# Four attention layers in one kernel: the normed layer's scores from rounded parts in three passes, its squares summed from turned x, the context split in halves

## The chip, the cores and the metric

The kernel runs on one core of a Trainium2 chip. Its time is the device time of one execution in microseconds (us). TensorE does the matrix products and writes them to PSUM (8 banks of 512 float32 columns); VectorE, ScalarE and GpSimd do everything else. Each engine runs its own list of instructions in order, and semaphores tie the lists together. The profile calls the engines PE (PEld for its weight loads), DVE, ACT, POOL, and SP for the queue that starts most transfers.

## The reference

x is 4 batches of 512 rows by 128 columns, the context 4 batches of 77 keys by 256. Four cross-attention layers follow one another, each adding its output to x. Layers 0, 2 and 3 have 16 heads of 64 columns and a bias on four marked keys:

```
q, k, v = x @ Wq, ctx @ Wk, ctx @ Wv            # heads of 64
logits  = q.k / 8 + col_bias                    # -20 on marked keys where a mask is 0
x       = softmax(logits) @ v @ Wo + bo + x
```

Layer 1, the normed layer, has 16 heads of 8 columns on 4 key heads, and norms its rows first:

```
xn = x * rsqrt(mean(x*x) + 1e-5) * norm_w
x  = x + softmax((xn @ wq).k / sqrt(8)) @ v @ wo
```

All in float32.

## The kernel before, in words

The 2048 rows of x are 16 tiles of 128 rows, four to a batch; x is kept turned (channels on partitions, `xT`). A tile's scores are 16 heads times 77 keys = 1232 columns in PSUM banks 0 to 2. Steps are named by layer and number: `scores1.15` is the scores of layer 1, tile 15.

For each tile, `scores` (TensorE) is followed by `shift` on DVE (L907: in layers 0, 2 and 3 the bias is added, L915; then the maximum of each head, L918, and its subtraction in two parts, L928), `exp` on ACT (L784), `sum` on DVE (L932: the sums, L935, and their reciprocal, L937), the scaling on POOL (L1025), two `turn` steps on TensorE that transpose the probabilities (L610) and the copies of those by ACT (L768). After four tiles `out` (layer 1: `o` and `proj`) multiplies them with the values, and `residual` (DVE, L939) adds the batch to `xT`. The next layer's scores of a batch wait for that batch's residual alone, so layers overlap.

The scores of one tile can't start before `shift` of the tile before has read the banks (`pe.wait_ge(s_shift, ...)`, L579 and L605).

Large-layer scores are float32 products in three passes of rounded parts (L606: hi by hi, hi by lo, lo by hi; a "hi" is the value rounded to fp32r, a "lo" the rest). In layers 0, 2 and 3 `k`, `m` and `v` prepare a layer on TensorE: `k` (L485) is the keys, `m` (L501) the keys times Wq, with the rounding (ACT) and the rest (DVE, L894 to L905) behind each. They, the turns and some others share three pairs of PSUM banks, two once scores run (`free_banks`, L221 to L229); a step can write a pair when the last one's reader is done (`take`, L433).

The normed layer's scores (`group_scores`, L574) are plain float32 products of `queries` (x times wq, `query`, L567, copied by ACT, L806) with blocks of keys that POOL spreads out (L978). Heads 0 to 7 use rows 0 to 63 of the array, heads 8 to 15 rows 64 to 127, four products to a tile; the fourth waits for the first because both write bank 1 (L585). The profile shows each float32 product as two records. For the norm, ACT squares a batch of xT (L803), TensorE multiplies the squares with a column of ones (`sums`, L692), and POOL makes the factors from the sums (L1017), which `exp` applies.

At the start TensorE multiplies zeros to no purpose (`keep_warm`, L430), once in each of three places: while the marked keys are found, before the context is turned, and behind that (`turn_ctx`, L465, which turns the context's two halves of 128 channels into two banks; ACT rounds both in one instruction, L717, and DVE takes the rest in one, L891). `k0.0` waits for all of it (L489).

What sets the order of all this is written out: four lists of steps (`TENSOR_ORDER` and so on, L111 to L191), one for each engine; nothing is reordered at run time.

## Time and profile before

| | us |
|---|---|
| median of 3 runs (lowest to highest) | 412.25 (411.67 to 413.46) |
| the profiled execution's own time | 411.71 |
| its span, first to last instruction | 409.8 |

| engine | busy, us | share of the span |
|---|---|---|
| TensorE products (PE) | 399.5 | 97% |
| TensorE weight loads (PEld) | 304.1 | 74% |
| VectorE (DVE) | 351.0 | 86% |
| ScalarE (ACT) | 248.1 | 61% |
| GpSimd (POOL) | 218.1 | 53% |

A busy time is the length of the union of an engine's instructions as recorded. The ends of products are modelled and overlap the start of the next, so a short wait of TensorE can lie hidden in its busy time. The granted clock of TensorE is 1.00 in every stretch of the span. Terms used below: a row "<- PE ps L607" names what an idle engine waited for.

### The profile page before, as it was taken

The page shows a single profiled execution, that of the slowest core. Times are in us where ns is not written, and L with a number is a line of the kernel's source. Part 1 is how long each engine was busy: PE and PEld are TensorE (multiplying, and loading weights), DVE is VectorE, ACT ScalarE, POOL GpSimd, SP SyncE. Part 2 cuts the span into 40 slices and gives each one's busy share as a digit, 9 for nine tenths or more (in the row PEclk, how much of TensorE's full clock was granted, in tenths as well). Part 3 has the DMA queues.
Part 4 walks back from the last instruction along what each step waited for, and adds up shares of the span by engine and source line. Part 5 has one row for each costly group of instructions (what it writes and reads, how often), then busy time and mean ns, then how long its engine had stood idle before and what let it go on. Part 6 is the DMA issues. An engine that isn't in the chain of part 4 may idle for free.

```text
span 409.8 us, 7095 instructions
## 1 busy us (share of the span) xinstructions
PE 399.5 (97%) x2828; PEld 304.1 (74%) x2828; DVE 351.0 (86%) x450; ACT 248.1 (61%) x401; POOL 218.1 (53%) x177
## 2 busy tenths in 40 slices
PE   8989999999999999998999999999999999999997
PEld 4878876767555656674886877877589769999997
DVE  5869999999989999997899999999578997999650
ACT  4756683655455568657769766555655745753352
POOL 1633499544846464646567528445635642654440
DMA  8331110000000000021210010101110000000000
GB/s 273 118 91 41 54 51 2 0 2 1 2 0 0 2 0 2 26 53 53 77 53 2 2 52 2 51 2 52 50 28 2 0 2 2 14 13 14 26 14 27
DMA packets 8680, 12.85 MB, mean 31 GB/s; under 512 B 942, under 2 KB 3451, under 8 KB 8648
## 3 DMA queue, kind: packets, MB, share of 16 engines
q1 hardware_dynamic: 8472, 12.02, 9.7%
q8 instruction: 23, 0.38, 0.4%
q10 hardware_dynamic: 176, 0.39, 0.3%
q14 instruction: 9, 0.07, 0.1%
HBM read 11.35 MB, written 1.05 MB: 30 GB/s over the span
## 4 chain that ended last, share of the span: by engine, by line
PE 88%; DVE 7%; ACT 3%; issue 1%; DMA 1%; DVEq 0%
PE ps L607 20%; PE ps L658 16%; PE ps L618 15%; PE ps L482 10%; PE ps L678 9%; PE ps L586 4%; PE ps L510 3%; DVE mx L918 2%; DVE prob L928 2%; PE ps L562 2%; PE ps L636 2%; ACT pT L776 2%; PE ps L528 1%; DVE tot L935 1%; PE ps L643 1%; PE ps L431 1%
## 5 line engine op out<-in xcount | busy, mean ns | idle before, releaser
L928 DVE TENSOR_TENSOR prob<-ps,mx 128x539 f32<-128x539 f32 (+1 forms) x128 | 96.3, 795 | 6.4
L918 DVE TENSOR_REDUCE mx<-ps 128x16 f32<-128x1232 f32 x64 | 92.0, 1438 | 3.0 <-PE ps L586 1.2
L776 ACT COPY pT<-ps 128x512 f32<-128x512 f32 x128 | 68.7, 591 | 38.8 <-PE ps L618 37.9
L1045 POOL TENSOR_TENSOR prob<-prob,rec 128x1024 f32<-128x1024 f32 x48 | 91.7, 1911 | 0.0
L935 DVE TENSOR_REDUCE tot<-prob 128x16 f32<-128x1232 f32 x64 | 91.1, 1424 | 0.1
L792 ACT ACTIVATE prob<-prob 128x1232 f32<-128x1232 f32 x48 | 59.2, 1240 | 31.4 <-DVE prob L928 31.2
L658 PE MATMUL ps<-pT,vw 128*128 128x512 f32 (+1 forms) x160 | 76.2, 598 | 0.0
L618 PEld LDWEIGHTS ps<-vectors_sb,prob 128*128 128x128 f32 (+1 forms) x544 | 60.6, 140 | 17.8 <-issue 14.7
L618 PE MATMUL ps<-vectors_sb,prob 128*128 128x128 f32 (+1 forms) x544 | 71.4, 274 | 0.9 <-ACT pT L776 0.6
L1043 POOL TENSOR_TENSOR rest<-prob,rec 128x208 f32<-128x208 f32 x48 | 26.5, 551 | 85.4 <-DVE rec L937 84.0
L970 POOL TENSOR_TENSOR w_lo<-w_sb,w_hi 128x512 fp32r<-128x512 f32 (+1 forms) x28 | 35.0, 1258 | 44.9 <-ACT w_hi L712 34.7
L607 PE MATMUL ps<-m_hi,xT_hi 128*128 128x512 f32 x144 | 57.1, 396 | 1.8 <-DVE prob L928 1.8
L1029 POOL TENSOR_TENSOR prob<-prob,rec 128x1232 f32<-128x1232 f32 x16 | 36.0, 2250 | 31.3 <-DVE rec L937 31.2
L607 PE MATMUL ps<-m_hi,xT_lo 128*128 128x512 f32 x144 | 51.2, 355 | 0.0
L607 PE MATMUL ps<-m_lo,xT_hi 128*128 128x512 f32 x144 | 51.1, 355 | 0.0
L782 ACT COPY pT<-ps 104x256 f32<-104x256 f32 x64 | 24.0, 376 | 32.0 <-PE ps L618 32.0
L658 PEld LDWEIGHTS ps<-pT,vw 128*128 128x128 f32 (+1 forms) x160 | 27.3, 191 | 21.0 <-issue 20.8
L678 PE MATMUL ps<-vw,pT 128*128 128x128 f32 (+1 forms) x320 | 38.4, 275 | 0.0
L678 PEld LDWEIGHTS ps<-vw,pT 128*128 128x128 f32 (+1 forms) x320 | 37.0, 192 | 0.0
L607 PEld LDWEIGHTS ps<-m_hi,xT_hi 128*128 128x128 f32 x144 | 27.1, 188 | 12.1 <-DVE prob L928 5.1
L482 PE MATMUL ps<-ctx_hi,w_hi 128*128 128x308 f32 x100 | 32.1, 321 | 0.5 <-ACT pT L776 0.5
L607 PEld LDWEIGHTS ps<-m_lo,xT_hi 128*128 128x128 f32 x144 | 27.2, 189 | 5.7 <-issue 1.6
(113 smaller groups left out, 573.0 us busy)
## 6 DMA issues: line engine op xcount, KB each, us to landing
w_sb<-in_w SPq DMA_DIRECT2D x36, 256.0 KB, 2.6
xT<-in_x SPq DMA_DIRECT2D x4, 256.0 KB, 5.5
out_x<-out_sb SPq DMA_DIRECT2D x7, 128.0 KB, 1.8
ctx_sb<-in_ctx ACTq DMA_DIRECT2D x1, 308.0 KB
w_sb<-in_w SPq DMA_DIRECT2D x2, 128.0 KB, 2.1
vectors_sb<-in_vectors SPq DMA_DIRECT2D x1, 205.5 KB, 4.8
out_x<-out_sb SPq DMA_DIRECT2D x2, 64.0 KB, 1.5
pT<-in_ranks ACTq DMA_DIRECT2D x1, 70.1 KB
```

Source lines behind the costliest of these rows:

```text
L482: mm = nc.tensor.matmul(ps[:, bank + u, 0:BK], part, context, start=(n == 0), stop=(n == len(passes) - 1))
L607: mm = nc.tensor.matmul(ps[:, bank, 0:n], x_, m_[:, at:at + n], start=(step == 0), stop=(step == 2))
L618: mm = nc.tensor.transpose(ps[0:rows, bank + c // 4, c % 4 * P:(c % 4 + 1) * P], source[:, at:at + rows], ident_sb)
L658: mm = nc.tensor.matmul(ps[:, OUT_BANK], vw[0:rows, b, c], pT[0:rows, b % 2, c], start=(c == 0), stop=(c == NCHUNK - 1))
L678: mm = nc.tensor.matmul(ps[:, out_bank(l, g), (t - first) * C:(t - first + 1) * C], pT[0:rows, b % 2, c, j * P:(j + 1) * P], vw[0:rows, b, c],
L776: last = nc.scalar.copy(to[:, 4 * i:4 * i + 4], ps[:, bank + i].rearrange("p (c n) -> p c n", n=P))
L792: nc.scalar.activation(prob[:, t % RING], prob[:, t % RING], ACT.Exp, scale=scale).then_inc(s_exp, 1)
L918: nc.vector.tensor_reduce(mx[:, t % RING], by_heads, AX.X, ALU.max).then_inc(s_max, 1)
L928: nc.vector.tensor_tensor(by_head(prob[:, t % RING])[:, heads], by_heads[:, heads], mx[:, t % RING, heads].unsqueeze(2).to_broadcast([P, n ...
L935: nc.vector.tensor_reduce(tot[:, t % RING], by_head(prob[:, t % RING]), AX.X, ALU.add).then_inc(s_sum, 1)
L1029: nc.gpsimd.tensor_tensor(by_head(prob[:, t % RING]), by_head(prob[:, t % RING]), rec[:, t % RING].unsqueeze(2).to_broadcast([P, HEADS, KE ...
L1045: nc.gpsimd.tensor_tensor(middle, middle, by_two.to_broadcast([P, PAIRS, 2, HALF]), ALU.mult).then_inc(s_prob, 1)
```

## The change

**The normed layer's scores.** `queries` is gone. `newx` of layer 0 leaves its rounded part in `xT_hi` (ACT) and its rest in `xT_lo` (a new DVE step `newx`, `split_queries`, one for each batch). The keys get a rest too: a new DVE step `k1.0` takes it from PSUM, 308 columns, and a new POOL step `lows` spreads it out for each batch, 616 columns, into the part of `vw` that the normed layer doesn't use. A tile's scores are now twelve fp32r products: for each half three passes over 512 columns and three over 104. The halves lie at columns 0 and 920 of the three banks, and `shift` subtracts eight heads and eight, where it took seven and nine.

**The sums of squares.** ACT squares no xT any more. `sums` turns four tiles of xT (four transposes), and ACT squares each of them out of PSUM and sums it in the same instruction (four instructions of 128 columns in place of one of 512 and one of 4).

**The context.** ACT and DVE split its halves in two instructions each, `k0.0`'s first group waits pass by pass, and the order of passes is hi by hi, lo by hi, hi by lo.

**Idle products.** 512 columns twice at the start (once before), 512 before the context is turned, 128 behind it (512 before).

**Order and memory.** All four lists are rewritten. On TensorE, `vw1.0` and `out0.18` now come behind `scores1.0`, `newx0.0` and `newx0.1` just ahead of it; `turn1.22` comes behind `scores1.15`; `k2.3` stands among the `m2` steps; `v2.0` comes behind `scores2.0` and `turn1.25` ahead of it; `out2.22` and `out2.23` come behind `scores3.0`. On DVE, `sum1.12` comes behind `shift1.15`, between `m2.2` and `k2.3`. `group_out` has two buffers for four.

The diff, cut to its core:

```diff
+
+NORMED_HALF = HK // 2
+NORMED_AT = (0, 3 * 512 - NORMED_HALF)
...
-        key_copies, xsq = spare[:, 0:BK], spare[:, BK:BK + SEQ]
+        key_copies, xsq = kT_hi[:, 0], spare[:, BK:BK + SEQ]
+        key_lows = spare[:, 2 * BK + SEQ:3 * BK + SEQ]
+        lows = lent("lows", [P, BATCH, NCHUNK, C], F32R)
+        group_lows = lows[:, :, NCHUNK // 2:].rearrange("p b c n -> p b (c n)")[:, :, 0:2 * GK]
...
-            def keep_warm(n):
-                for _ in range(n):
-                    nc.tensor.matmul(ps[:, OUT_BANK], xsq[:, 0:P], xsq, start=True, stop=True)
+            def keep_warm(*columns):
+                for n in columns:
+                    nc.tensor.matmul(ps[:, OUT_BANK, 0:n], xsq[:, 0:P], xsq[:, 0:n], start=True, stop=True)
...
-            keep_warm(1)
+            keep_warm(512, 512)
...
-            keep_warm(1)
+            keep_warm(512)
...
+                keep_warm(128)
+
+            def wait_context(n):
+
+                if n == 0:
+                    pe.wait_ge(s_half_hi, 1)
+                elif n == 2:
+                    pe.wait_ge(s_half_lo, 1)
+                elif n == 3:
+                    pe.wait_ge(s_act, BY_ACT["ctx", 0, 0, 0])
+                elif n == 5:
+                    pe.wait_ge(s_dve, BY_DVE["ctx", 0, 0, 0])
+
+            def context_product(bank, l, name, p, u, first=False):
                 hi, lo = halves(w_hi, l, name, p), halves(w_lo, l, name, p)
                 at = slice(u * P, (u + 1) * P)
                 passes = [(part[:, kc, at], context[:, kc])
-                          for kc in range(KC) for part, context in ((hi, ctx_hi), (hi, ctx_lo), (lo, ctx_hi))]
+                          for kc in range(KC) for part, context in ((hi, ctx_hi), (lo, ctx_hi), (hi, ctx_lo))]
                 for n, (part, context) in enumerate(passes):
+                    if first:
+                        wait_context(n)
                     mm = nc.tensor.matmul(ps[:, bank + u, 0:BK], part, context, start=(n == 0), stop=(n == len(passes) - 1))
...
             def group_scores(l, t):
                 b, j = t // TPB, t % TPB
                 if j == 0:
-                    pe.wait_ge(s_act, BY_ACT["newx", l - 1, b, 0])
+                    pe.wait_ge(s_dve, BY_DVE["newx", l - 1, b, 0])
                     pe.wait_ge(s_blocks, 1)
+                    pe.wait_ge(s_lows, b + 1)
                 pe.wait_ge(s_shift, 2 * (l * TILES + t))
-
-                for step, (half, at, n) in enumerate(((0, 512, 104), (1, 1024, 208), (0, 0, 512), (1, 616, 408))):
+                cols = slice(j * P, (j + 1) * P)
+                keys, low_keys = group_keys[place(b) // 2][:, place(b) % 2], group_lows[:, b]
+
+
+                passes = ((xT_hi, keys), (xT_hi, low_keys), (xT_lo, keys))
+                rest_of_half = 2 * GK - 512
+
+                def product(half, step, bank, to, at, n):
                     rows = slice(HDIM * half, HDIM * half + HDIM)
-                    keys = group_keys[place(b) // 2][rows, place(b) % 2, at - 2 * GK * half:at - 2 * GK * half + n]
-                    if step == 3:
-                        pe.wait_ge(s_first, t + 1)
-                    mm = nc.tensor.matmul(ps[:, at // 512, at % 512:at % 512 + n], queries[rows, b, j * P:(j + 1) * P],
-                                          keys, start=True, stop=True)
-                    if step == 0:
-                        mm.then_inc(s_first, 1)
+                    x_, keys_ = passes[step]
+                    return nc.tensor.matmul(ps[:, bank, to:to + n], x_[rows, b, cols], keys_[rows, at:at + n],
+                                            start=(step == 0), stop=(step == 2))
+
+                product(0, 0, 1, 0, 512, rest_of_half)
+                product(1, 0, 2, 0, rest_of_half, 512)
+                product(0, 1, 1, 0, 512, rest_of_half)
+                product(0, 2, 1, 0, 512, rest_of_half).then_inc(s_first, 1)
+                product(0, 0, 0, 0, 0, 512)
+                product(1, 1, 2, 0, rest_of_half, 512)
+                product(0, 1, 0, 0, 0, 512)
+                product(1, 2, 2, 0, rest_of_half, 512)
+                product(0, 2, 0, 0, 0, 512).then_inc(s_half_scores, 1)
+                pe.wait_ge(s_first, t + 1)
+                for step in range(3):
+                    mm = product(1, step, 1, 512 - rest_of_half, 0, rest_of_half)
                 mm.then_inc(s_scores, 1)
...
                 bank = take("sums", l, g)
-                pe.wait_ge(s_xsq, g + 1)
+                pe.wait_ge(s_resid, nth("residual", l - 1, g))
                 for j in range(TPB):
-                    mm = nc.tensor.matmul(ps[:, bank, j:j + 1], xsq[:, j * P:(j + 1) * P], ones[:], start=True, stop=True)
+                    mm = nc.tensor.transpose(ps[:, bank, j * C:(j + 1) * C], xT[:, g, j * P:(j + 1) * P], ident_sb)
                 mm.then_inc(s_full, 1)
...
-                act.wait_ge(s_full, FULL["ctx", l, 0, 0])
-                nc.scalar.copy(ctx_hi[:], ps[:, bank:bank + 2, 0:BK]).then_inc(s_act, 1)
+                for kc in range(KC):
+                    act.wait_ge(s_full, FULL["ctx", l, 0, 0] - 1 + kc)
...
                 if l == NORMED - 1:
-                    if g >= 1:
-                        act.wait_ge(s_full, FULL["sums", NORMED, g - 1, 0])
-                    nc.scalar.activation(xsq, xT[:, g], ACT.Square).then_inc(s_xsq, 1)
                     bank = slot_banks("newx", l, g)
                     act.wait_ge(s_full, FULL["newx", l, g, 0])
-                    nc.scalar.copy(queries[:, g], ps[:, bank]).then_inc(s_act, 1)
+                    nc.scalar.copy(xT_hi[:, g], ps[:, bank]).then_inc(s_act, 1)
                     return
...
                 bank = slot_banks("sums", l, g)
                 act.wait_ge(s_full, FULL["sums", l, g, 0])
-                nc.scalar.copy(sumsq[:, TPB * g:TPB * (g + 1)], ps[:, bank, 0:TPB]).then_inc(s_act, 1)
+                for j in range(TPB):
+                    last = nc.scalar.activation(ps[:, bank, j * C:(j + 1) * C], ps[:, bank, j * C:(j + 1) * C], ACT.Square,
+                                                accum_out=sumsq[:, TPB * g + j:TPB * g + j + 1])
+                last.then_inc(s_act, 1)
 
...
                 bank = slot_banks("ctx", l, 0)
-                dve.wait_ge(s_act, BY_ACT["ctx", l, 0, 0])
-                nc.vector.tensor_tensor(ctx_lo[:], ps[:, bank:bank + 2, 0:BK], ctx_hi[:].bitcast(F32), ALU.subtract
-                                        ).then_inc(s_dve, 1)
+                for kc in range(KC):
+                    if kc == 0:
+                        dve.wait_ge(s_half_hi, 1)
+                    else:
...
                 dve.wait_ge(s_act, BY_ACT["k", l, p, 0])
+                if l == NORMED:
+                    nc.vector.tensor_tensor(key_lows, ps[:, bank, 0:BK], key_copies.bitcast(F32), ALU.subtract).then_inc(s_dve, 1)
+                    return
...
+            def split_queries(l, b):
+                bank = slot_banks("newx", l, b)
+                dve.wait_ge(s_act, BY_ACT["newx", l, b, 0])
+                nc.vector.tensor_tensor(xT_lo[:, b], ps[:, bank], xT_hi[:, b].bitcast(F32), ALU.subtract).then_inc(s_dve, 1)
...
                     dve.wait_ge(s_biased, nth("shift", l, t) - (TILES if l > NORMED else 0))
-                nc.vector.tensor_reduce(mx[:, t % RING], by_heads, AX.X, ALU.max).then_inc(s_max, 1)
+                halves = [by_heads[:, 0:FIRST_HEADS], by_heads[:, FIRST_HEADS:]]
+                if l == NORMED:
+                    dve.wait_ge(s_half_scores, t + 1)
+                    halves = [by_head(score_banks[:, at:at + NORMED_HALF]) for at in NORMED_AT]
+                    by_heads = bass.AP(score_banks.tensor, score_banks.offset, [
+                        score_banks.ap[0], (NORMED_AT[1], 2), (KEYS, HEADS // 2), (1, KEYS)])
+                    to = mx[:, t % RING].rearrange("p (a h) -> p a h", a=2)
+                else:
+                    to = mx[:, t % RING]
...
-                for heads in (slice(0, FIRST_HEADS), slice(FIRST_HEADS, HEADS)):
+                first = HEADS // 2 if l == NORMED else FIRST_HEADS
+                for scores_, heads in zip(halves, (slice(0, first), slice(first, HEADS))):
                     number = heads.stop - heads.start
-                    nc.vector.tensor_tensor(by_head(prob[:, t % RING])[:, heads], by_heads[:, heads],
+                    nc.vector.tensor_tensor(by_head(prob[:, t % RING])[:, heads], scores_,
...
+            def low_blocks(l, b):
+
+                if b == 0:
+                    pool.wait_ge(s_dve, BY_DVE["k", l, 0, 0])
+                pool.wait_ge(s_resid, nth("residual", l - 1, b))
+                wide = [P, 2 * GROUP_HEADS, KEYS]
+                copies = key_lows[:, place(b) * KEYS:(place(b) + 1) * KEYS]
+                nc.gpsimd.tensor_tensor(group_lows[:, b].rearrange("p (h k) -> p h k", k=KEYS),
+                                        copies.unsqueeze(1).to_broadcast(wide),
+                                        head_of_two.unsqueeze(2).to_broadcast(wide), ALU.mult).then_inc(s_lows, 1)
+
```

## Rows read from the trace of the kernel before

**Rows 1.** the page: busy time of each engine, share of the span, instructions

```profile
PE 399.5 (97%) x2828; PEld 304.1 (74%) x2828; DVE 351.0 (86%) x450; ACT 248.1 (61%) x401; POOL 218.1 (53%) x177
```

**Rows 2.** stages: us, busy PE, PEld, DVE, ACT, POOL (instructions), clock, DMA, GB/s

```profile
9.30:24.30 15.00, 14.30 (x110) 12.12 (x110) 12.90 (x19) 11.90 (x20) 7.09 (x6) 1.00 0.45 134
24.30:107.30 83.00, 79.76 (x555) 60.35 (x553) 75.84 (x95) 49.55 (x80) 51.27 (x44) 1.00 0.08 25
107.30:182.00 74.70, 74.33 (x438) 45.99 (x437) 71.22 (x81) 47.88 (x81) 42.28 (x27) 1.00 0.02 6
182.00:197.60 15.60, 14.53 (x115) 9.28 (x115) 11.44 (x15) 10.99 (x18) 6.29 (x5) 1.00 0.26 79
197.60:298.60 101.00, 100.18 (x696) 74.34 (x694) 91.34 (x116) 65.76 (x106) 59.95 (x47) 1.00 0.11 32
298.60:409.80 111.20, 108.89 (x910) 98.29 (x908) 83.84 (x110) 57.73 (x94) 50.38 (x42) 1.00 0.05 13
```

**Rows 3.** DVE's waits from 26.2 to 182: us in total, times, longest

```profile
DVE ps L915 <- PE ps L607: 4.8, 5, 2.1
DVE mx L918 <- PE ps L586: 1.2, 3, 0.5
```

**Rows 4.** DVE by line: busy us, mean ns of one, idle before

```profile
L928 DVE TENSOR_TENSOR prob<-ps,mx 128x539 f32<-128x539 f32 (+1 forms) x128 | 96.3, 795 | 6.4
L918 DVE TENSOR_REDUCE mx<-ps 128x16 f32<-128x1232 f32 x64 | 92.0, 1438 | 3.0 <-PE ps L586 1.2
L935 DVE TENSOR_REDUCE tot<-prob 128x16 f32<-128x1232 f32 x64 | 91.1, 1424 | 0.1
L905 DVE TENSOR_TENSOR m_lo<-ps,m_hi 128x616 fp32r<-128x616 f32 x24 | 18.2, 794 | 7.8 <-ACT m_hi L742 7.6
...
L937 DVE RECIPROCAL rec<-tot 128x16 f32<-128x16 f32 x64 | 16.2, 253 | 2.2
```

**Rows 5.** timeline of TensorE from 161.4: start, length, line

```profile
161.61 1.47 PE L586 MATMUL ps<-m_first,queries 64*128 64x104 f32 x8
163.01 1.19 PE L618 MATMUL ps<-vectors_sb,prob 128*104 128x128 f32 x9
```

**Rows 6.** timeline of TensorE, rounded products of 512 and 208 columns

```profile
262.05 0.39 PE L607 MATMUL ps<-m_lo,xT_hi 128*128 128x512 f32 x1
262.28 0.40 PE L607 MATMUL ps<-m_hi,xT_lo 128*128 128x512 f32 x1
...
263.30 0.28 PE L607 MATMUL ps<-m_lo,xT_hi 128*128 128x208 f32 x1
263.42 0.27 PE L607 MATMUL ps<-m_hi,xT_lo 128*128 128x208 f32 x1
```

**Rows 7.** timeline of TensorE, pairs of 64-row products of 308 columns

```profile
284.53 0.30 PE L510 MATMUL ps<-kT_lo,w_hi 64*128 64x308 f32 x2
284.67 0.30 PE L510 MATMUL ps<-kT_hi,w_lo 64*128 64x308 f32 x2
```

**Rows 8.** TensorE's products and loads by line and shape: busy us, mean ns

```profile
L696 PE MATMUL ps<-ones,values_or_spare 128*128 128x1 f32 x32 | 4.0, 246 | 0.0
...
L689 PE MATMUL ps<-vectors_sb,xT 128*128 128x128 f32 x16 | 2.4, 273 | 0.0
...
L510 PEld LDWEIGHTS ps<-kT_hi,w_hi 64*128 64x128 f32 x48 | 4.5, 183 | 10.3 <-DVE m_lo L905 7.2 <-DVE kT_lo L897 2.0 <-issue 1.1
```

**Rows 9.** timeline of the start: idle products, context

```profile
1.44 2.08 PE L431 MATMUL ps<-values_or_spare 128*128 128x512 f32 x2 [1.44 <-DVE values_or_spare L839]
...
7.27 2.00 PE L431 MATMUL ps<-values_or_spare 128*128 128x512 f32 x2
7.52 0.67 ACT L717 CAST ctx_hi<-ps 128x616 fp32r<-128x616 f32 x1 [0.56 <-PE ps L472]
...
8.29 0.80 DVE L891 TENSOR_TENSOR ctx_lo<-ps,ctx_hi 128x616 fp32r<-128x616 f32 x1 [1.26 <-ACT ctx_hi L717]
```

**Rows 10.** DVE's waits from 182 to 198

```profile
DVE m_lo L905 <- ACT m_hi L742: 3.3, 4, 0.8
```

More of the change, by code:

```diff
@@ new lines @@
+out0.4 out0.5 scores0.9 turn0.10 turn0.11 turn0.12 turn0.13 scores0.10 out0.6 out0.7 turn0.14 turn0.15 scores0.11
+out0.8 out0.9 out0.10 turn0.16 scores0.12 turn0.17 sums1.0 out0.11 turn0.18 scores0.13 turn0.19 out0.12 out0.13
+out0.14 scores0.14 turn0.20 turn0.21 out0.15 turn0.22 turn0.23 scores0.15 turn0.24 turn0.25 out0.16 newx0.0 newx0.1
+out0.17 scores1.0 sums1.1 out0.18 out0.19 scores1.1 turn0.26 turn0.27 out0.20 out0.21 turn0.28 turn0.29 scores1.2
+out0.22 out0.23 turn0.30 scores1.3 turn0.31 turn1.0 out0.24 out0.25 out0.26 scores1.4 turn1.1 turn1.2 out0.27
@@ L278, in build @@
         inv = sb("inv", [P, TILES])
+        group_out = lent("group_out", [P, 2, SEQ])
         ctx_sb = sb("ctx_sb", [KEYS, BATCH, CTX])
@@ L642, in project @@
                 pe.wait_ge(s_kept, b + 1)
-                nc.tensor.matmul(ps[:, bank], wo_normed, group_out[:, b], start=True, stop=True).then_inc(s_full, 1)
+                nc.tensor.matmul(ps[:, bank], wo_normed, group_out[:, b % 2], start=True, stop=True).then_inc(s_full, 1)
             def output(l, n):
```

184 lines of the change are left out of this document (90 added, 94 removed).

## The prediction, made before the kernel ran

> **What bounds the kernel now.** I first read the busy times [rows 1]: TensorE 97%, VectorE (DVE) 86%, nothing else over 61%. An average can't tell which of the two bounds a stage, so next the stages [rows 2], cut where the first product starts (9.3) and where scores0.0, scores1.0, scores1.15, scores2.0 and scores3.0 start. From 24.3 to 182.0 DVE is busy 75.84 + 71.22 = 147.1 of 157.7 us. Of the 10.6 left, [rows 3] puts down 4.8 + 1.2 = 6.0 to waits for scores; 2.1 of that is the wait ahead of the first tile. The other 4.6 over 32 tiles is 0.14 a tile, the handing over between dependent instructions. So the reader is to see that DVE has next to nothing to spare there: about 6.0 - 2.1 = 3.9 us. A normed tile costs it 1.44 + 2 x 0.795 + 1.42 + 0.25 = 4.70 us [rows 4], and 15 tiles take 74.7 us, 4.98 each [rows 2]; residuals and layer 2's keys fill most of the rest. From 197.6 on TensorE is busy 100.18 of 101.0 and 108.89 of 111.2 us, and DVE has room [rows 2].
>
> TensorE is just as full between 107.3 and 182.0 by its busy time, 74.33 of 74.70 us, but its weight loads fill only 45.99 of it, 62% [rows 2]. Taken at its word the busy time would hand every microsecond of product that is saved to the clock. The Trainium skill (Trainium Kernel Development and Optimization, section Performance Expectations) calls matmul busy time a bad metric, since matmuls are pipelined, and weight loads' busy share a good one. By the first the saving worked out below comes off the time, by the second none of it does while DVE is full. I go with DVE's account, which needs neither.
>
> **The change, part by part.**
>
> *Products of the normed layer.* Today a tile's scores hold TensorE 163.01 - 161.61 = 1.40 us [rows 5]. After it each half has three rounded products of 512 columns and three of 104. One of 512 follows the last after 0.23, one of 208 after 0.12 [rows 6]. Pairs of 64-row products, one on each half of the array, follow each other after 0.14 for 308 columns, the same 0.45 ns a column [rows 7], so the halves do run beside each other. The trace has no rounded product of 104 columns: between 0.05 (the same rate) and 0.12 (as for 208). That bounds a tile by 3 x 0.23 + 3 x 0.05 = 0.84 and 3 x 0.23 + 3 x 0.12 = 1.05; nearest is the 208 row, so 1.05, and 16 x 0.35 = 5.6 us of TensorE go (0 to 9).
>
> Against this stands the Trainium skill (TensorE: Matmul & The Clock Gate, section Part 3, on what overlaps): a weight load overlaps a running matmul only when its row group is another. The passes of one half change weights within one row group, so each product would wait for its load. The pairs of [rows 7] change weights at each step of 0.14 and run at the plain column rate, so the trace disagrees. What it would do here is the last rival.
>
> *Sums.* Eight records per batch, 4.0 us in all, give way to four transposes, which cost 2.4 for the 16 of another step [rows 8]: 1.6 us of TensorE go (0 to 2). Together 7.2 us. On ACT one square of a batch and a small copy become four squares with sums. ACT is idle 74.7 - 47.9 = 26.8 us of that stage [rows 2], and it works some tiles ahead of the factors' use, so I cost it nothing; without that cover four instructions at no more than the 0.67 of a 616-column one [rows 9] are 2.7 us a batch.
>
> *DVE.* The queries' rest is a new subtraction of 512 columns out of PSUM per batch: the same on 616 takes 0.79 [rows 4], so 0.66 in proportion and 0.79 at most; I take 0.67, four times 2.7. The keys' rest, half of 616 columns, is 0.4. Nothing on DVE goes: the maximum and the subtraction read as many columns as before. So +3.1 us (to 3.6), all in the stage where DVE is full. Behind the queries' rest waits the first scores of its batch; on DVE at least one more sum or shift lies between the two, so it adds no wait beyond its length. If ACT is late with the rounded part, DVE stands up to 0.8 each time, as it does for another rounded part [rows 10].
>
> *POOL.* Four spreads of 616 columns; POOL is idle 32.4 us of the stage [rows 2], so nothing; if its list runs late, a batch's first scores wait for one instruction, 42.28/27 = 1.6 us on average there. The two buffers of `group_out` are free two batches before: nothing.
>
> *Start.* Rounding (0.67) and rest (0.80) of the context run one behind the other, and the first product follows at 9.3 [rows 9]. In halves the second half's pieces lie beside the first's passes, and the idle product behind (7.27, 2.00 long) is a quarter as wide. That is worth up to 0.67/2 + 0.80/2 + the waits between = 1.2. Against it the first idle product, 2.08 now [rows 9], is doubled: it runs to about 5.4 and holds up the products that find the marked keys, up to 1.2 late. Behind this DVE's list of 12.90 in 15.0 us [rows 2] leaves at most 2.1. I take -0.7 (-1.5 to +0.6).
>
> *Order.* sum1.12 (1.42 + 0.25) moves behind shift1.15: -1.7 before 182.0, +1.7 behind it. turn1.22 moves behind scores1.15: 8 x 0.15 = +1.2 for TensorE after 182.0 [rows 8]. v2.0 passes scores2.0 and out2.22 and out2.23 pass scores3.0; all stay between 182.0 and the end, where TensorE is full.
>
> *The sum.* scores1.15: start -0.7; DVE +3.1 - 1.7; the 1.2 of waits for the normed scores [rows 3] go, as those shrink by a quarter: -0.5 in all. From there TensorE's list sets the end: +1.2 for the turn, -0.35 for scores1.15 itself, and -0.5 for waits that its smaller load recovers (0 to -3). Total -0.15. The profiled execution took 411.71, with 1.9 us around its span of 409.8; so 411.5. The median of the runs is 412.25, 0.5 above that execution. The 7.2 us saved on TensorE are mostly spent waiting for DVE.
>
> **The rivals.**
>
> *TensorE's saving comes through.* DVE's waits go together: the 3.9 of [rows 3] and the 3.3 of [rows 10]. For it: TensorE is the busiest engine, and DVE's waits name it. Against: DVE takes 3.1 more. Time: beside the 1.2 already counted, 6.0 more go, 411.5 - 6.0 = 405.5; all of TensorE's 7.2 with the start would be 411.7 - 7.9 = 403.8.
>
> *Slower: the preparation of layer 2.* Between 182.0 and 197.6 `m2` runs on two pairs of banks, and DVE is busy 11.44 and waits 3.3 for ACT's rounded part, so 14.7 of 15.6 us [rows 2, 10]. After it sum1.12 (1.7) stands there between m2.2 and k2.3, and TensorE can't write m2.4 until k2.3's rest has freed its pair. If the waits for ACT stay, the stage takes 1.7 longer. v2.0, 1.7 long (12 x 0.14), no longer fills it and is due in layer 2, where TensorE has 0.8 to spare. 411.5 + 1.7 + 1.7 = 414.9. It decides once DVE's waits for ACT there don't fall below 3.3 - 1.7 = 1.6. For it: both engines are full; against: TensorE comes to the stage with less to do.
>
> *The passes don't overlap their loads.* Each of a half's six products adds its load of 0.18 [rows 8]: 0.84 + 6 x 0.18 = 1.92 a tile, 0.25 more than the 1.67 for which DVE works on the last tile's sums meanwhile. 16 x 0.25 = 4.0 on DVE's path: 411.5 + 4.0 = 415.5. Against it speak [rows 7].
>
> **How the numbers follow.** No change to speak of, 411.5 (409.5 to 413.5): 0.43. The saving comes through, at least half of it (404 to 409.5): 0.35. Layer 2's preparation, 413.5 to 416: 0.17. Loads in the way, 415.5: 0.05. The range for 8 in 10 is 405 to 415.5. A measurement of this kernel can tell 0.5%, 2.1 us: below 410.2 is faster, above 414.3 slower. Faster: 0.35 + 0.05 from the low side of the first case = 0.40. Slower: 0.05 and most of the third, 0.18. Within: 0.42.
>
> **What would show it.** A tile's twelve products in 0.9 to 1.1 us, beside a normed tile that still takes 4.9 or more; the new DVE steps at 0.67; DVE's waits for normed scores gone; TensorE's share falling between scores1.0 and scores1.15 by some 7 us; scores1.15 at 181 to 183 and scores2.0 at 196 to 199. I'd be wrong if scores1.15 came before 178 (DVE had room) or if the stage behind it took over 17 us.

## The result, and the profile after

| kernel | median, us | lowest to highest | runs |
|---|---|---|---|
| before, same calls | 412.07 | 411.5 to 413.85 | 9 |
| changed | 411.0 | 410.61 to 411.3 | 9 |
| changed, once more in a later call (before 411.63 there) | 411.44 | 410.65 to 412.42 | 12 |

The ratio to the kernel before is 0.9964 [0.9949, 0.9979], and 0.9987 [0.9973, 1.0001] the second time: 0.1 to 0.4% faster, inside the 0.5% that counts as no change. The forecast was 411.5. The profiled execution took 411.0, its span 409.2. A median from one call and one from another differ by some 0.5 us for the same kernel, so below the traces are compared too, and their starts taken out. The profiled execution of one experiment (the first of the two more forms of the start) ran at a granted clock of 0.755 and took 495 us; its trace is not used.

First the page of the changed kernel: busy times, then the chain of waits over the whole span by engine and by line.

```profile
PE 395.6 (97%) x2878; PEld 306.6 (75%) x2878; DVE 352.2 (86%) x456; ACT 251.5 (61%) x426; POOL 222.7 (54%) x180
...
PE 76%; DVE 19%; ACT 3%; issue 1%; DVEq 0%; ACTq 0%
```

TensorE lost 3.9 us of busy time against [rows 1], DVE gained 1.2. The span lost 0.6. The stages, cut at the same steps as [rows 2] (us, busy PE, PEld, DVE, ACT, POOL, clock, DMA, GB/s):

```profile
7.70:23.20 15.50, 14.89 (x111) 12.37 (x112) 12.84 (x21) 12.86 (x23) 5.15 (x4) 1.00 0.52 165
23.20:106.30 83.10, 79.56 (x543) 58.94 (x542) 76.57 (x97) 50.69 (x86) 56.65 (x48) 1.00 0.08 24
106.30:179.90 73.60, 70.85 (x483) 48.70 (x482) 70.51 (x82) 50.17 (x101) 43.38 (x30) 1.00 0.03 8
179.90:195.60 15.70, 13.61 (x116) 8.88 (x117) 13.01 (x17) 12.24 (x20) 6.56 (x5) 1.00 0.22 67
195.60:295.50 99.90, 99.17 (x700) 74.88 (x698) 90.90 (x115) 64.36 (x102) 57.83 (x45) 1.00 0.12 33
295.50:409.20 113.70, 111.30 (x917) 99.57 (x914) 84.93 (x111) 58.64 (x95) 52.70 (x44) 1.00 0.04 13
```

Read downwards: layers 0 and 1 start 1.1 earlier than before and the normed stage is 1.1 shorter. From scores1.15 on the kernel is longer by 1.4: the next stage is 0.1 longer, the one behind it 1.1 shorter, and the last, where `out2.22` and `out2.23` now stand, 2.5 longer.

The new steps by line (busy us, mean ns of one | idle before):

```profile
L955 DVE TENSOR_TENSOR xT_lo<-ps,xT_hi 128x512 fp32r<-128x512 f32 x4 | 2.7, 670 | 0.0
L940 DVE TENSOR_TENSOR values_or_spare<-ps,kT_hi 128x308 f32<-128x308 f32 x1 | 0.5, 470 | 0.0
...
L854 ACT ACTIVATE ps<-ps 128x128 f32<-128x128 f32 x16 | 4.3, 268 | 2.9 <-PE ps L731 2.9
L854 ACT ACTIVATION_READ_ACCUMULATOR ps<-ps 128x1 f32 x16 | 3.0, 188 | 0.0
```

And a normed tile's products on TensorE (start, length, line; to be held against [rows 5] and [rows 6]):

```profile
126.00 0.50 PE L609 MATMUL ps<-m_lo,xT_hi 64*128 64x104 f32 x2
126.15 0.27 PE L609 MATMUL ps<-lows,xT_hi 64*128 64x104 f32 x1
126.27 0.27 PE L609 MATMUL ps<-m_lo,xT_lo 64*128 64x104 f32 x1
126.34 0.39 PE L609 MATMUL ps<-lows,xT_hi 64*128 64x512 f32 x1
126.38 0.46 PE L609 MATMUL ps<-m_lo,xT_hi 64*128 64x512 f32 x1
126.57 0.39 PE L609 MATMUL ps<-m_lo,xT_lo 64*128 64x512 f32 x1
126.68 0.39 PE L609 MATMUL ps<-lows,xT_hi 64*128 64x512 f32 x1
...
126.91 0.39 PE L609 MATMUL ps<-m_lo,xT_lo 64*128 64x512 f32 x2
127.23 1.30 PE L652 MATMUL ps<-vectors_sb,prob 128*104 128x128 f32 x10
```

A tile holds TensorE 127.23 - 126.00 = 1.23 us, for 1.40 before. Half 0's three products of 104 columns start 0.15, 0.12 and 0.11 apart, and its three of 512 at 126.38, 126.68 and 126.91.

Which engine sets the normed stage? The view for that is the chain of waits cut to the stage, one line for each kernel. This one is of the kernel before, 107 to 182; it was not among the rows that the prediction used:

```profile
by line: PE ps L586 22.6%; PE ps L658 15.9%; PE ps L618 15.5%; DVE prob L928 8.0%; DVE mx L918 7.4%; PE ps L482 7.0%; DVE tot L935 5.4%; PE ps L636 5.1%; PE ps L572 2.5%; PE ps L696 2.4%; PE ps L643 2.3%; PE ps L546 1.6%; ACT pT L776 1.4%; 
```

and this one is of the changed kernel, same stretch:

```profile
by line: PE ps L609 22.1%; PE ps L652 17.5%; PE ps L692 10.6%; DVE prob L988 10.1%; DVE mx L977 9.6%; PE ps L670 7.8%; DVE tot L995 3.6%; PE ps L564 2.9%; PE ps L590 2.6%; PE ps L500 2.3%; ACT pT L812 2.2%; issue 2.1%; PE ps L731 1.6%; ACT 
```

TensorE's lines are three quarters of the first and over two thirds of the second, with the normed scores in front (22.6% and 22.1%). DVE's maximum, subtraction and sum make up 21% and 23%. DVE's new rest (L955) is not on it at all.

### The profile page after: what moved, and what is told of

Its sections match the earlier page's. It is cut to its first block, busy times and chain, and to the rows that moved or that the text cites. A ratio compares the mean times of both kernels' runs of the same rounds, so it can differ in the third digit from the quotient of the medians.

```text
span 409.2 us, 7253 instructions
## 1 busy us (share of the span) xinstructions
PE 395.6 (97%) x2878; PEld 306.6 (75%) x2878; DVE 352.2 (86%) x456; ACT 251.5 (61%) x426; POOL 222.7 (54%) x180
## 3 DMA queue, kind: packets, MB, share of 16 engines
HBM read 11.35 MB, written 1.05 MB: 30 GB/s over the span
## 4 chain that ended last, share of the span: by engine, by line
PE 76%; DVE 19%; ACT 3%; issue 1%; DVEq 0%; ACTq 0%
PE ps L641 16%; PE ps L652 14%; PE ps L692 11%; PE ps L712 9%; PE ps L500 8%; DVE mx L977 6%; DVE prob L988 6%; PE ps L609 4%; DVE tot L995 4%; PE ps L580 3%; PE ps L528 2%; PE ps L670 2%; PE ps L546 1%; PE ps L436 1%; ACT m_hi L778 1%
## 5 line engine op out<-in xcount | busy, mean ns | idle before, releaser
L988 DVE TENSOR_TENSOR prob<-ps,mx 128x539 f32<-128x539 f32 (+2 forms) x128 | 96.3, 795 | 7.8 <-PE ps L652 1.5
```

Of the source, the lines that this page charges most:

```text
L988: nc.vector.tensor_tensor(by_head(prob[:, t % RING])[:, heads], scores_, mx[:, t % RING, heads].unsqueeze(2).to_broadcast([P, number, KEYS ...
```

## The experiments

Six theories, A to F, were set against each other. A, the prediction's: DVE sets the time up to scores1.15, TensorE from there on. B: TensorE sets all of it, and what it saves comes off the time. C, D and F concern single steps. E came up after the first four runs: both lists are nearly full in the normed stage, TensorE's sets it, and DVE's lies a little below.

The table puts all runs whose traces are used side by side. The starts are those of TensorE's first product of each step in the profiled execution; "normed stretch" is scores0.0 to scores1.15 (layer 0 with it), "tail" is scores1.15 to the end of the last product.

| kernel | median, us | ratio to before | k0.0 | scores0.0 | normed stretch | tail |
|---|---|---|---|---|---|---|
| before | 411.63 to 412.07 | 1 | 9.32 | 24.30 | 157.69 | 225.51 |
| changed | 411.0 | 0.9964 [0.9949, 0.9979] | 7.65 | 23.17 | 156.70 | 226.93 |
| changed, again | 411.44 | 0.9987 [0.9973, 1.0001] | 8.35 | 23.87 | 156.74 | 226.96 |
| no rest | 411.55 | 0.9986 [0.9973, 0.9998] | 8.07 | 23.61 | 156.76 | 226.98 |
| one pass | 409.13 | 0.9933 [0.9911, 0.9955] | 7.37 | 22.90 | 155.07 | 226.65 |
| both | 407.50 | 0.9891 [0.9870, 0.9912] | 8.29 | 23.82 | 153.40 | 226.66 |
| TensorE heavier | 414.96 | 1.0070 [1.0054, 1.0087] | 8.15 | 23.68 | 160.00 | 227.17 |
| other order of products | 411.58 | 0.9992 [0.9981, 1.0003] | 7.34 | 22.87 | 157.09 | 226.99 |
| rests on POOL | 412.13 | 0.9999 [0.9988, 1.0010] | 8.11 | 23.64 | 157.53 | 226.95 |
| old order | 425.89 | 1.0328 [1.0299, 1.0357] | 7.79 | 23.97 | 172.18 | 225.46 |
| context whole | 412.11 | 0.9996 [0.9985, 1.0008] | 9.65 | 24.94 | 156.39 | 226.97 |
| idle as before | 412.35 | 1.0012 [1.0000, 1.0024] | 8.07 | 23.69 | 156.74 | 226.96 |
| idle 512 and 128 first | 411.01 | 0.9986 [0.9974, 0.9998] | 7.65 | 24.33 | 156.77 | 226.97 |

Two things are seen at once. The tail is rigid: with the new order it lies between 226.65 and 227.17 whatever happens ahead of it, so each microsecond won or lost before scores1.15 arrives at the end. And the normed stretch repeats to 0.1 us where nothing between scores0.0 and scores1.15 differs (156.70, 156.74, 156.74, 156.77), except that with the latest start (context whole) it is 0.3 shorter, 156.39. The start wanders by 1.0. Of the kernel before there is one profile.

**DVE's new rests taken away.** The step `newx` leaves DVE's list, and the scores wait for ACT's rounded part instead.

```diff
-                    pe.wait_ge(s_dve, BY_DVE["newx", l - 1, b, 0])
+                    pe.wait_ge(s_act, BY_ACT["newx", l - 1, b, 0])
```

> The changed kernel without DVE's new step newx (four subtractions of 670 ns, 2.7 us); the third pass reads what stood in xT_lo before, so the queries' rest is left out of the result, while TensorE issues the same products. Theory A (DVE sets the time up to scores1.15, and TensorE's list from there to the end): scores1.15 comes 2.4 to 3.0 earlier than the 179.87 of the changed kernel, and the end 1.5 to 3.0 earlier than its 411.0, so 408.0 to 409.5. Theory B (TensorE sets that stretch, DVE's wait is only named after it): scores1.15 within 0.5 of 179.9, time 410.5 to 411.3.

Measured 411.55, normed stretch 156.76 for 156.70: nothing, to 0.1 us. Theory A falls. DVE's waits from 23 to 183 tell where the 2.7 us went (us in total, times, longest), first in the changed kernel, then here:

```profile
DVE ps L965 <- PE ps L641: 4.3, 3, 2.2
DVE mx L977 <- PE ps L609: 0.7, 1, 0.7
DVE mx L977 <- issue: 0.2, 1, 0.2
```

```profile
DVE ps L965 <- PE ps L641: 4.3, 3, 2.2
DVE mx L977 <- PE ps L609: 1.9, 4, 0.7
DVE tot L995 <- ACT prob L828: 0.9, 2, 0.5
DVE prob L988 <- PE ps L652: 0.5, 1, 0.5
```

Without the rests DVE waits 7.6 us for 5.2: of the 2.7 us that it was spared it stands still for 2.4.

**One pass of three.** TensorE's list loses eight of a normed tile's twelve products.

```diff
-                for step in range(3):
-                    mm = product(1, step, 1, 512 - rest_of_half, 0, rest_of_half)
+                mm = product(1, 0, 1, 512 - rest_of_half, 0, rest_of_half)
```

> The changed kernel with the first of the three passes alone in the normed layer's scores: four products a tile for twelve; the products with the two rests are left out, and every step of DVE, ACT and POOL stays. A tile's products take some 0.45 to 0.6 us for 1.23, so TensorE has 16 x 0.63 to 0.78 = 10 to 12 us less to do. Theory A (DVE sets the time up to scores1.15): scores1.15 no more than 1.0 earlier than 179.87 (the 0.7 that DVE still waits for normed scores, and a little), TensorE idle 12 to 14 us between scores1.0 and scores1.15 for 2.75, time 410.0 to 411.0. Theory B (TensorE's saving comes off the time): scores1.15 8 to 12 earlier, time 399 to 403.

A tile took 0.59 to 0.80, so some 15 x 0.6 = 9 us left TensorE's list ahead of scores1.15. The stretch lost 1.63. Neither theory had that: B's 8 to 12 is far off, and A allowed 1.0. The chain of this kernel, 107 to 182, says who took over:

```profile
by line: DVE prob L981 32.1%; DVE mx L970 29.8%; DVE tot L988 25.3%; issue 5.7%; DVE xT L1007 3.5%; DVE xT_lo L948 2.4%; DVE kT_lo L935 1.0%; PE ps L609 0.9%; DVE rec L990 0.7%; DVEq L976 0.4%
```

Now all of it is DVE, and the rests (here L948) are on it. So DVE's list alone takes 155.07, 1.63 less than what TensorE's makes of the stretch. That is theory E.

**Both together.** The edits of the last two runs in one kernel.

```diff
-                product(0, 1, 1, 0, 512, rest_of_half)
-                product(0, 2, 1, 0, 512, rest_of_half).then_inc(s_first, 1)
...
-                    pe.wait_ge(s_dve, BY_DVE["newx", l - 1, b, 0])
+                    pe.wait_ge(s_act, BY_ACT["newx", l - 1, b, 0])
```

> The changed kernel with the first pass alone in the normed layer's scores (as in the run with one pass) and without the queries' rest on DVE (as in the run without that step): the products with the rests and the rests of the queries are left out. Theory E (TensorE's list and DVE's list up to scores1.15 are both without slack, so taking from one gives little and taking from both gives more): 405.8 to 407.6, that is 1.5 to 3.3 below the 409.13 of one pass, though the step's removal alone gave nothing. Theory F (the rests stand where DVE waits for something else than TensorE, ACT's exponentials or POOL, and are never on the path): 408.6 to 409.6.

407.50, stretch 153.40: the removal that was worth nothing in the full kernel is worth 155.07 - 153.40 = 1.67 once TensorE is out of the way. E holds, F falls. The new rests thus raised DVE's floor by 1.7 us, but the floor is not what the changed kernel stands on.

**TensorE heavier.** One product of 512 columns twice in each normed tile.

```diff
+                nc.tensor.matmul(ps[:, 0, 0:512], xT_hi[0:HDIM, b, cols], keys[0:HDIM, 0:512], start=True, stop=True)
                 product(0, 0, 0, 0, 0, 512)
```

> The changed kernel with one product of 512 columns issued twice in each normed tile, so that a tile's scores take 1.23 + 0.23 = 1.46 us, about the 1.40 of the kernel before; DVE, ACT and POOL as in the changed kernel. TensorE gets 16 x 0.23 = 3.7 us more in a stage where it was idle 2.75. Theory E (both lists without slack): scores1.15 2.0 to 3.7 later, time 413.0 to 414.7, so that what was saved on TensorE is what paid for the new steps. Theory A (DVE alone sets the stage): TensorE takes it from its idle time, scores1.15 at most 1.0 later, 411.0 to 412.0.

A tile took 1.46; 15 tiles ahead of scores1.15 add 15 x 0.23 = 3.45, and the stretch grew by 3.30. Nearly every microsecond put on TensorE comes out, though the stage shows it 2.75 us idle. Its stages from scores1.0 and from scores1.15:

```profile
106.80:183.70 76.90, 74.30 (x498) 48.73 (x497) 71.27 (x82) 49.91 (x101) 43.26 (x30) 1.00 0.02 7
183.70:199.70 16.00, 13.91 (x118) 8.96 (x118) 13.17 (x17) 12.55 (x20) 6.82 (x5) 1.00 0.25 73
```

The weight loads fill 48.73 of 76.90 us, 63%, TensorE's busy time 97%. The prediction weighed the Trainium skill's sentence (Trainium Kernel Development and Optimization, section Performance Expectations) that matmul busy time is a bad metric for how close a kernel is to roofline and weight loads' busy share a good one. Which engine sets a stage is another question: here the busy share pointed to that engine, and the load share did not.

**Another order of a tile's products.** Half 1's first product leads, and its second and third stand earlier.

```diff
-                product(0, 0, 1, 0, 512, rest_of_half)
                 product(1, 0, 2, 0, rest_of_half, 512)
+                product(0, 0, 1, 0, 512, rest_of_half)
                 product(0, 1, 1, 0, 512, rest_of_half)
+                product(1, 1, 2, 0, rest_of_half, 512)
                 product(0, 2, 1, 0, 512, rest_of_half).then_inc(s_first, 1)
                 product(0, 0, 0, 0, 0, 512)
-                product(1, 1, 2, 0, rest_of_half, 512)
-                product(0, 1, 0, 0, 0, 512)
                 product(1, 2, 2, 0, rest_of_half, 512)
+                product(0, 1, 0, 0, 0, 512)
```

> The changed kernel with the twelve products of a normed tile in another order: half 1's first product of 512 columns leads, and its second stands ahead of half 0's third product of 104, where it stood behind half 0's first of 512. In the changed kernel half 0 takes 0.15, 0.11, 0.11 for its products of 104, then 0.30 and 0.23 to the next of 512; the 0.30 is the place where both halves start one at a time. If it is the order that stretches it: a tile takes 1.14 to 1.18 for 1.23, and as TensorE's list sets the normed stage (3.3 us more there came out whole), 15 x 0.05 to 0.09 = 0.8 to 1.3 off scores1.15 and the end, 409.9 to 410.6. If each product costs its own least time in that row half whatever stands between: 1.23 again, 411.0 to 411.5.

A tile took 1.26 (median) for 1.23. The end of one tile's products:

```profile
126.77 0.39 PE L609 MATMUL ps<-m_lo,xT_lo 64*128 64x512 f32 x1
126.81 0.27 PE L609 MATMUL ps<-lows,xT_hi 64*128 64x104 f32 x1
126.92 0.27 PE L609 MATMUL ps<-m_lo,xT_lo 64*128 64x104 f32 x1
127.13 1.08 PE L652 MATMUL ps<-vectors_sb,prob 128*104 128x128 f32 x8
```

Half 0's first product of 512 starts as late as before (126.25, 0.38 behind the tile's first at 125.87), so moving the other half out of its way frees nothing. This order doesn't shorten the tile; no third one was run. The stretch grew by 0.39 for 15 x 0.03 = 0.45 more on TensorE: one to one again.

**The rests on POOL.** ACT copies queries and keys a second time, unrounded, and POOL subtracts.

```diff
-                    nc.scalar.copy(xT_hi[:, g], ps[:, bank]).then_inc(s_act, 1)
+                    nc.scalar.copy(xT_hi[:, g], ps[:, bank])
+                    if g:
+                        act.wait_ge(s_rests, g)
+                    nc.scalar.copy(xsq, ps[:, bank]).then_inc(s_act, 1)
...
+            def rests(l, b):
+                pool.wait_ge(s_act, BY_ACT["newx", l - 1, b, 0])
+                nc.gpsimd.tensor_tensor(xT_lo[:, b], xsq, xT_hi[:, b].bitcast(F32), ALU.subtract).then_inc(s_rests, 1)
```

> The changed kernel with both new rests taken off DVE: ACT copies the turned queries and the normed layer's keys a second time, unrounded, into SBUF (four of 512 columns and one of 308, about 0.6 and 0.4 us), and POOL subtracts (about 1.2 us each); newx0.0 and newx0.2 come one or two tiles earlier on TensorE and ACT. DVE loses 2.7 + 0.5 = 3.2 us of its list before scores1.15. Theory A: scores1.15 2.4 to 3.2 earlier than 179.87, and the time 408.0 to 409.5, as TensorE still has 2.75 idle in layer 1's stage to give and is full behind it. Rival D (POOL and ACT are late with the rests: a batch's first scores wait for ACT 1.2 and POOL 1.2): each of the four batches loses up to 1 us, time 410.5 to 413. Theory B: no change, 411.0.

412.13, stretch 157.53, 0.83 longer. Taking work from DVE could not help, by the first run; the loss came with `newx0.0`, which had been moved ahead of scores0.15: from scores0.12 to scores0.15 this kernel took 16.90 (84.77 to 101.67), the one without rests 15.59 (84.78 to 100.37), and `newx0.0`, just ahead of scores0.15 (at 101.11), had waited 0.51 for ACT to copy a turn. From scores1.0 to scores1.15 the kernel lost nothing (73.31 for 73.56). So rival D's time came, but not by its mechanism of a loss in each batch.

**The changed instructions in the old order.** All four lists as in the kernel before, the new steps put in by hand.

```diff
-... scores0.14 turn0.20 turn0.21 out0.15 turn0.22 turn0.23 scores0.15 turn0.24 turn0.25 out0.16 newx0.0 newx0.1
+... turn0.16 turn0.17 out0.8 out0.9 newx0.0 scores0.12 out0.10 out0.11 turn0.18 turn0.19 scores0.13 out0.12
```

> The instructions of the changed kernel in the order of the kernel before on all four engines; the new steps are put in by hand: on DVE k1.0 behind shift0.5, newx0.0 to newx0.3 behind sum0.10, sum1.0, shift1.7 and shift1.10, on POOL lows1.0 to lows1.3 behind sum0.13, sum0.15, sum1.3 and sum1.7. If the change in the arithmetic carries the result and the order only follows: 410.5 to 412.0. If the order is what pays (it puts the rests where DVE waits and brings sum1.12 behind scores1.15): 412.5 to 415.

425.89, beyond both expectations, and for a reason of the hand-made places. TensorE's waits from 23 to 183:

```profile
PE ps L652 <- DVE xT_lo L955: 7.9, 2, 4.3
PE ps L731 <- DVE xT_lo L955: 2.0, 1, 2.0
```

The turned queries hold one of two pairs of PSUM banks until DVE has taken their rest, and here two turns and one `sums` that want that pair stand ahead of the scores that DVE works on first. TensorE's clock adds to it: the granted clock is 1.00 up to 117.9 and then 0.50 for 6.8 us, and again 0.50 for 3.4 us from 155.4 and from 172.5, during the first of these waits (4.26) and 0.6 behind the ends of the other two (2.02 and 3.64). So this run doesn't tell what the old order is worth up to scores1.15. It does tell it behind, where the clock is 1.00: the tail is 225.46, that of the kernel before (225.51), with the changed code. The 1.4 us that the changed kernel loses there come from the order. The traces show two places. Its list has one step more behind scores1.15, `turn1.22`, which held TensorE for 0.85 in the kernel before (177.57 to 178.42). And from scores1.15 to scores2.0 TensorE is idle 15.70 - 13.61 = 2.09 us, for 1.07 before [rows 2] and 1.09 in this run; 1.02 of it is one wait ahead of `turn1.24`, where `v2.0` stood before. In the changed kernel:

```profile
194.58 1.28 PE L652 MATMUL ps<-vectors_sb,prob 128*128 128x128 f32 x10 [1.02 <-DVE m_lo L950]
```

No run takes one of the two away alone.

**The start: context whole.** One rounding and one rest for both halves, and `k0.0` waits for both; all else as changed.

```diff
-                for kc in range(KC):
-                    act.wait_ge(s_full, FULL["ctx", l, 0, 0] - 1 + kc)
-                    nc.scalar.copy(ctx_hi[:, kc], ps[:, bank + kc, 0:BK]).then_inc(s_half_hi if kc == 0 else s_act, 1)
+                act.wait_ge(s_full, FULL["ctx", l, 0, 0])
+                nc.scalar.copy(ctx_hi[:], ps[:, bank:bank + 2, 0:BK]).then_inc(s_act, 1)
```

> The changed kernel with the context rounded and its rest taken in one instruction each, and k0.0 waiting for both, as before; idle products and all else as in the changed kernel. Theory A (the start is one chain up to DVE's full stretch, so what it loses is lost at the end): k0.0's first product starts 0.7 to 1.2 later than 7.65, shift0.0, scores1.15 and the end as much later, time 411.5 to 412.2, which is the time of the kernel before. Rival C (the 1.1 us at the start came from the narrower idle product behind the context, or are taken up by waits further on): k0.0 within 0.5, or the end within 0.3 of 411.0.

TensorE's start shows the wait, as theory A of that text had it:

```profile
7.74 0.43 PE L436 MATMUL ps<-values_or_spare 128*128 128x128 f32 x2
9.66 0.38 PE L494 MATMUL ps<-ctx_hi,w_hi 128*128 128x308 f32 x1 [1.49 <-DVE ctx_lo L922]
```

k0.0 came 1.3 to 2.0 later than in the two profiles of the changed kernel (0.7 to 1.2 was expected), scores0.0 1.1 to 1.8, and the time rose by 0.7 to 1.1, to that of the kernel before. Without the halves nothing is left of the gain.

**The start: idle products as before.** 512 columns once, 512, and 512 behind the context.

```diff
-            keep_warm(512, 512)
+            keep_warm(512)
...
-                keep_warm(128)
+                keep_warm(512)
```

> The changed kernel with the idle products of the kernel before: 512 columns once at the start, 512 ahead of the context's turning, 512 behind it; the context in halves as in the changed kernel. If the halves alone pay at the start: k0.0's first product within 0.5 of the 7.4 to 8.35 that the changed start showed in six profiles, time 411.0 to 411.5. If the doubled idle product ahead is what brings TensorE's products of 512 columns from 0.95 us a record to 0.43 before the context is turned, and the narrow one behind keeps the way free: the turning takes 1.24 for 0.70, the idle product behind it 2.0, and k0.0 starts at 9.1 to 9.4 in spite of the halves, time 412.0 to 412.8.

The turning took longer, as expected, but k0.0 started at 8.07, not at 9.1 to 9.4: the third idle product was half over when TensorE's records became short. TensorE's start in this run, then in the changed kernel:

```profile
4.40 2.05 PE L436 MATMUL ps<-values_or_spare 128*128 128x512 f32 x2
6.25 1.23 PE L477 MATMUL ps<-order,ctx_sb 77*128 77x77 f32 x8
7.27 1.37 PE L436 MATMUL ps<-values_or_spare 128*128 128x512 f32 x2
8.07 0.71 PE L500 MATMUL ps<-ctx_hi,w_hi 128*128 128x308 f32 x1
```

```profile
5.47 1.32 PE L436 MATMUL ps<-values_or_spare 128*128 128x512 f32 x2
6.63 0.70 PE L477 MATMUL ps<-order,ctx_sb 77*128 77x77 f32 x8
7.16 0.43 PE L436 MATMUL ps<-values_or_spare 128*128 128x128 f32 x2
7.66 0.38 PE L500 MATMUL ps<-ctx_hi,w_hi 128*128 128x308 f32 x1
```

The median, 412.35, is 0.9 to 1.4 above the changed kernel's, and the ten runs fall into 411.58 to 412.02 and 412.69 to 413.21. So the idle products of the change are worth about 1 us on the average, but not in each execution. Without the halves, or without these idle products, the time is that of the kernel before: the gain at the start needs both.

**Two more forms of the start.** The first of these ran with 512 and 224 columns, 256, and 128 behind. The second was meant to have 512 columns once at the start; what ran had 512 and 128 there, 512 ahead of the context's turning and 128 behind, so its text on record is of another kernel, and only its time and its starts count here.

```diff
-            keep_warm(512, 512)
+            keep_warm(512, 224)
...
-            keep_warm(512)
+            keep_warm(256)
```

> The changed kernel with the idle products cut to the gaps that the trace shows: 512 and 224 columns at the start (1.43 to about 4.1, when the marked keys are ready, where 512 twice held them up until 5.0), 256 ahead of the context's turning, 128 behind. The whole list shifted by a constant from scores2.0 to the end in every run so far, and a start of 0.7 more or less came out at the end, so k0.0 at 6.8 to 7.4 should give 410.0 to 410.9. Rival: the shorter second product leaves TensorE at its slow records while the context is turned and during k0.0, whose products then follow each other after 0.28 for 0.14; shift0.0 is not earlier and the time is 411.0 to 412.0.

> As the run before, but with 512 columns once at the start, so that TensorE stands still from 3.3 to 4.0. If only the amount of idle work counts, as the run before, within 0.3. If the pause is what holds the records slow, the context's turning takes 1.24, k0.0's first products follow each other after 0.28, and shift0.0 comes 0.5 to 1.5 later than in the run before, time 411.0 to 412.3.

The first gave a median of 412.10 over eleven executions between 410.71 and 413.59 (0.9994 to 1.0020 of before). The gain of 0.4 to 1.0 did not come. The second gave 411.01, no better than the changed kernel. No version that does all of the work beats the changed kernel here.

## Why the prediction was right, and where it was wrong

The time fell into the forecast's own case, 411.0 for 411.5. Its main reason did not hold, and three of its terms were off and made up for each other: normed stretch +0.2 forecast (DVE +3.1 - 1.7, waits -1.2), -1.0 measured; start -0.7 forecast, -1.1 at scores0.0 measured; behind scores1.15 +0.35 forecast, +1.4 measured. Together -0.15 forecast and -0.7 measured. That the sum came out so near is luck: the stretch was forecast longer and got shorter, and the tail gave back more than the stretch had won.

- **"I go with DVE's account": this is the step that failed.** DVE had next to nothing to spare, as [rows 2] and [rows 3] say, but so had TensorE, and its list came first: 3.45 us more on TensorE made the stretch 3.30 longer (TensorE heavier), and 2.7 us less on DVE made it no shorter (no rest). DVE's list alone takes 155.07, below the 156.70 of the stretch (one pass). The prediction saw DVE's waits for scores and called the rest of DVE's time full; it did not read the chain of waits cut to the stage. That chain stood almost wholly on TensorE's lines from 107 to 134 and from 151 to 182 before the change, and on DVE's between.
- **DVE, +3.1.** The size was right: 670 ns four times, 470 once. The place was wrong: the four rests stand where DVE would have waited, and cost 0.0 (no rest). They raise DVE's floor by 1.7 (both).
- **Group scores, 1.05 a tile.** 1.23 was measured, above the upper bound of 1.05, so 2.7 us were saved for 5.6. The bound took three products of 104 at 0.12 and three of 512 at 0.23. The products of 104 cost that (0.38 for three); the two gaps between half 0's products of 512 are 0.30 and 0.23, and 0.32 goes by from the last to the turn behind it, in place of 0.23 each. The other order of products that was run did not change that.
- **Sums, -1.6.** On TensorE the four batches now take 0.44 to 0.59 each, for 0.81 to 0.94: -1.5. On ACT, priced at nothing, they are not always covered. A square of 128 columns takes 268 ns and a second record of 188 follows it, but these overlap: the four of a batch take 1.2 us, and a turn waits for the bank pair. In the changed kernel the chain runs through it once, at the third batch. The chain's rows, and then TensorE's own:

```profile
142.82 0.59 ACT xT_hi L839
143.41 1.13 ACT ps L854 x8
...
144.67 1.28 PE ps L652 x10
```

```profile
142.56 1.88 PE L692 MATMUL ps<-pT,vw 104*128 104x512 f32 x4
144.67 1.28 PE L652 MATMUL ps<-vectors_sb,prob 128*128 128x128 f32 x10 [0.23 <-ACT ps L854]
```

  The chain has 1.1 us of squares, but TensorE works on other products meanwhile and stands still for 0.23. So the wait that the squares end is 0.2 us, near the prediction's nothing. No run took them away alone.
- **Start, -0.7.** -1.7 at k0.0 and -1.1 at scores0.0 in the profile compared, the latter inside the range of -1.5 to +0.6; the second profile of the same kernel gave -1.0 and -0.4. Over the eight profiles with this start scores0.0 lies at 22.87 to 23.88, -0.85 on the average against the one profile before, so the term was about right and a part of the -1.1 is chance. The doubled idle product did hold up the marked keys (the product that finds them started at 5.01 for 3.89), and was repaid, since the turning then took 0.70 for 1.24.
- **sum1.12 and layer 2's preparation.** The rival's condition came true: DVE's waits for ACT from 180 to 196 fell from 3.3 to 2.5 and not below 1.6. But the stage took 15.70 for 15.60, and its price of 1.7 for `sum1.12` was wrong: DVE was busy 13.01 there for 11.44, and its waits shrank with it. Its other term was nearer: `v2.0` no longer fills the stage, and TensorE waits 1.02 in its place, a part of the 1.4 lost in the tail.
- **Loads in the way.** 1.92 a tile was the price, 1.23 the measurement. The Trainium skill's rule (TensorE: Matmul & The Clock Gate, section Part 3) that a weight load overlaps only a product of another row group would add a load to each product of 512 columns; the trace disagrees there: half 0's last two start 0.23 apart, the column rate of [rows 6], each with new weights.
- **What was to show it.** The new steps at 0.67 and 73.6 / 15 = 4.9 us a tile were as stated. DVE's waits for normed scores fell from 1.2 to 0.7, not to nothing. A tile in 0.9 to 1.1 was not met, nor scores1.15 at 181 to 183 (179.87) and scores2.0 at 196 to 199 (195.62); TensorE's busy time in the stage fell by 3.5, not 7.

Where the saving went, then: TensorE's list lost 2.7 + 1.5 us, nearly all before scores1.15. About 1.0 came off the normed stretch. Between scores1.0 and scores1.15 TensorE's busy time fell by 3.5, but its idle time rose from 0.37 to 2.75. Its waits there, before and then after:

```profile
PE ps L546 <- ACT pT L776: 0.2, 1, 0.2
```

```profile
PE ps L609 <- DVE prob L988: 1.6, 4, 0.8
PE ps L670 <- ACT pT L818: 0.8, 1, 0.8
PE ps L652 <- ACT ps L854: 0.2, 1, 0.2
```

Without the rests and with TensorE heavier the same three waits stand there, at 1.4 to 1.6, 0.8 and 0.2. So neither the rests nor the shorter products make them. Whether the new order does isn't separated by these runs, as the old order could not be run without new waits. Of the 2.1 won by scores1.15 with the start, 1.4 was given back in the tail by the order.

## What to carry to other kernels

Where two engines are both over 95% of a stage, read the chain of waits cut to that stage before choosing the one that bounds it, and test it by adding work to one engine and taking work from the other. The chain names what ended last, not what its removal would give: 1.1 us of squares stood on it here, and the wait that they ended was 0.23. New work on the second engine was free here as long as it landed where that engine would have waited, and its price appeared only when the first engine got faster. A step that holds one of two bank pairs until another engine has read it costs what the next user of the pair waits, far more than its own length: the same rests cost 0.0 in one order and 9.9 us of TensorE's waits, with a lower clock behind them, in another.

## What the runs showed of the hardware

- At the start TensorE's plain products of 512 columns follow each other after 0.85 to 1.02 a record, and later after 0.43 (four in 1.72), and the moment of the step differs from one execution to the next: the idle product ahead of the context's turning took between 1.10 and 2.02 in ten profiles with the same idle products ahead of it, and k0.0 began between 7.34 and 8.35 for it where the context was in halves. The granted clock of the profile reads 1.00 there, so only the lengths show it. The Trainium skill (TensorE: Matmul & The Clock Gate, section Part 1) says that the engine begins at 1.2 GHz, that work releases 2.4 GHz, and that the moment varies from run to run; the lengths agree.
- A square with its sum on ACT is two records: 268 ns for 128 columns and 188 ns to read the sum out. They overlap: the next square starts 0.29 behind the last, and the four of a batch take 1.2 us.
- Rounded products of 64 rows and 104 columns follow each other after 0.11 within one half, where 0.05 would be the column rate (104 columns at the 0.45 ns of [rows 7]); beside half 0's products of 512 columns the second of half 1's follows the first after 0.05.
- In the old order TensorE stood still for 4.26, 2.02 and 3.64 us in the normed stage, and the granted clock fell from 1.00 to 0.50 (2.4 to 1.2 GHz) during the first of these waits and 0.6 us behind the ends of the others, for 6.8, 3.4 and 3.4 us. Four products of 512 columns took 3.21 us there, and 1.72 at 1.00.
